# The first layer's norms and similarity sums, on tiles whose partitions hold shares of 4 to 16 batches

## What was changed

The tiles that the first stage works on hold other elements. Batches are taken in blocks of 4, 4, 8, 8, 8, 8, 8 and 16. In a block of n batches the block's n*128 rows of x are dealt out so that partition p holds n rows following one another, and tile j holds the j-th of each: each tile has 128/n partitions of each batch, and a batch's norm sums over 128/n partitions and all n tiles. The sums over batches and features don't depend on how rows are dealt. The squares of a block's tiles are added up elementwise (VectorE for the first 8 batches, GpSimd for the others); four small fp32 matmuls against `part_of` sum over the partitions of each batch, and give n columns per 128 nodes with nodes on partitions. VectorE caps and inverts these, ScalarE takes the root and widens each column to 128/n columns, and four fp32 matmuls against the identity turn the result into one factor tile, which serves all n tiles of the block. The rounding of the squares, their remainders and the per-batch row matmuls are gone. All 64 tiles lie in memory at once; the ring's 32 places are loaded once more, with the last 32 batches in their usual layout, for the next stage.

In the diff the removed lines of functions that the listing above shows are cut; the constants add `part_of` (n columns, ones where a partition belongs to a batch of a block of n), made on GpSimd with three fills and six selects.

```diff
...
+    def normalise(self, dve, i, x, by, factors):
+        dve.wait_ge(self.scale_ready, factors)
         if i >= 4:
             dve.wait_ge(self.hi_ready, i - 3)
-        self.nc.vector.tensor_tensor(self.xn[:, i % 4, :], x, self.scale[:], ALU.mult).then_inc(self.normed, 1)
+        self.nc.vector.tensor_tensor(self.xn[:, i % 4, :], x, by[:], ALU.mult).then_inc(self.normed, 1)
...
...
+class Block:
+
+    def __init__(self, g, first, size):
+        self.g, self.first, self.size, self.last = g, first, size, first + size
+        self.parts = P // size
+        self.sums_at, self.invert_at, self.root_at, self.spread_at = (
+            (first - 6, first - 4, first - 3, first - 3) if g > 1 else (0, 1, 2, 2))
+
+def blocks_of(sizes):
+    ends = [sum(sizes[:g + 1]) for g in range(len(sizes))]
+    return [Block(g, end - size, size) for g, (end, size) in enumerate(zip(ends, sizes))]
+
+class Norms:
+
+    def __init__(self, nc, s, sb, sem, sq, acc, wide, banks, blocks):
+        self.nc, self.s, self.sq, self.acc, self.wide, self.banks, self.blocks = nc, s, sq, acc, wide, banks, blocks
+        self.block_of = {j: block for block in blocks for j in range(block.first, block.last)}
+        self.n2, self.inv2 = sb("n_n2", [P, CH * 16]), sb("n_inv2", [P, CH * 16])
+        self.n2_ok, self.capped, self.inverted, self.rooted = (
+            sem(n) for n in ("n2_ok", "n_capped", "n_inverted", "n_rooted"))
+    def adds(self, j, since=0):
+        return sum(min(max(j - b.first, 1 if j >= b.first else 0), b.size - 1)
+                   for b in self.blocks if since <= b.first <= j)
+    def add(self, vector, j, added, since=0):
+        block = self.block_of[j]
+        acc = self.acc[:, block.g % 2, :]
+        k = j - block.first
+        one = self.sq(j - 1) if k == 1 else acc
+        return vector.tensor_tensor(acc, one, self.sq(j), ALU.add).then_inc(added, 1)
+    def columns(self, block):
+        return self.banks[block.g % 2][:, 0:CH * block.size]
+    def sums(self, pe, block):
+        n = block.size
+        for c in range(CH):
+            mm = self.nc.tensor.matmul(self.columns(block)[:, c * n:(c + 1) * n],
+                                       self.acc[:, block.g % 2, c * P:(c + 1) * P], self.s.part_of[n][:],
+                                       start=True, stop=True)
+        mm.then_inc(self.n2_ok, 1)
+    def invert(self, dve, block):
+        w = CH * block.size
+        dve.wait_ge(self.n2_ok, block.g + 1)
+        self.nc.vector.tensor_scalar(self.n2[:, 0:w], self.columns(block), NORM_EPS * NORM_EPS, None,
+                                     ALU.max).then_inc(self.capped, 1)
+        dve.wait_ge(self.capped, block.g + 1)
+        if block.g:
+            dve.wait_ge(self.rooted, block.g)
+        self.nc.vector.reciprocal(self.inv2[:, 0:w], self.n2[:, 0:w]).then_inc(self.inverted, 1)
+    def take_root(self, act, block, scale_ready):
+        act.wait_ge(self.inverted, block.g + 1)
+        if block.g:
+            act.wait_ge(scale_ready, block.g)
+        self.nc.scalar.activation(self.wide.rearrange("p (a o) -> p a o", o=block.parts),
+                                  along(self.inv2[:, 0:CH * block.size], block.parts), ACT.Sqrt).then_inc(self.rooted, 1)
+    def spread(self, pe, block, scale_ready):
+        pe.wait_ge(self.rooted, block.g + 1)
+        for c in range(CH):
+            mm = self.nc.tensor.matmul(self.banks[block.g % 2][:, c * P:(c + 1) * P],
+                                       self.wide[:, c * P:(c + 1) * P], self.s.ident[:], start=True, stop=True)
+        mm.then_inc(scale_ready, 1)
 
 
 def first_similarity(nc, s, sb, sem, x, xr, banks, consts, small):
 
     nb = x.shape[0]
...
+    blocks = blocks_of((4, 4, 8, 8, 8, 8, 8, 16))
+    by_vector = 8
+    flat = x.rearrange("b l n -> (b l) n")
     xv = x.rearrange("b l n -> l b n")
...
+    low_tiles, high_tiles = s.place("x_low", 0, (AFTER_WEIGHTS, N)), s.place("x_high", AFTER_RING, (nb - RING - AFTER_WEIGHTS, N))
+    ring_tiles = s.place("x_ring", AFTER_WEIGHTS, (RING, N))
+    sq, acc = s.place("sq", EXTRA, (8, N)), s.place("acc", SPARE, (2, N))
+    wide = s.place("wide", SPARE + 2, (N,))
+    def tiles(i, k):
+        for of, since in ((high_tiles, RING + AFTER_WEIGHTS), (low_tiles, RING), (ring_tiles, 0)):
+            if i >= since:
+                return of[:, i - since:i - since + k, :]
+    tile = lambda i: tiles(i, 1).rearrange("p a n -> p (a n)")
+    sums = Sums(nc, s, sem, banks[:6], None)
+    norms = Norms(nc, s, sb, sem, lambda j: sq[:, j % 8, :], acc, wide[:], banks[6:8], blocks)
+    block_of = norms.block_of
+    loads = [(i, 1) for i in range(8)] + [(i, 2) for i in range(8, nb, 2)]
+    load_of = {i + k: n for n, (i, w) in enumerate(loads) for k in range(w)}
+    loaded = [sem(f"x_loaded{k}") for k in range(len(loads))]
+    ahead = [sem(f"x_ahead{k}") for k in range(8)]
+    squared, added_v, added_p = sem("squared"), sem("added_v"), sem("added_p")
     load_small, exponentials, shape_small, gates = small_inputs(nc, s, sb, sem, *small)
     fill, shape = consts
+    square_at = {j: -1 if j < 10 else int((j - 10) * 0.78) for j in range(nb)}
+    on_vector = lambda j: j < by_vector
+    def summed(eng, j):
+        if on_vector(j):
+            eng.wait_ge(added_v, norms.adds(j))
+        else:
+            eng.wait_ge(added_p, norms.adds(j, by_vector))
 
     def sync(sp):
-        for p in range(nb // 2):
+        for n, (i, k) in enumerate(loads):
+            block = block_of[i]
+            rows = flat[block.first * P:block.last * P, :].rearrange("(p j) n -> p j n", j=block.size)
+            sp.dma_start(tiles(i, k), rows[:, i - block.first:i - block.first + k, :]).then_inc(loaded[n], 16)
+        load_small(sp)
+        for p in range(RING // 2):
+            sp.wait_ge(sums.normed, 2 * p + 2)
             if p >= 8:
...
+                sp.wait_ge(ahead[p % 8], 16)
+            sp.dma_start(xr[:, 2 * p:2 * p + 2, :], xv[:, nb - RING + 2 * p:nb - RING + 2 * p + 2, :]).then_inc(ahead[p % 8], 16)
+        for k in range(8):
+            sp.wait_ge(ahead[k], 32)
 
     def scalar(act):
         def square(j):
...
+            act.wait_ge(loaded[load_of[j]], 16)
+            if j >= 8:
+                summed(act, j - 8)
+            nc.scalar.activation(sq[:, j % 8, :], tile(j), ACT.Square).then_inc(squared, 1)
+        act.wait_ge(s.shaped, 1)
+        nc.scalar.activation(warm[:], s.ident[:, 0:1], ACT.Sqrt)
+        for j in range(nb):
+            if square_at[j] < 0:
+                square(j)
+            if j == 5:
+                norms.take_root(act, blocks[0], sums.scale_ready)
+        for i in range(nb):
+            sums.high_part(act, i)
+            for block in blocks[1:]:
+                if block.root_at == i:
+                    norms.take_root(act, block, sums.scale_ready)
             for j in range(nb):
-                if (add_at[j] - 2 if j != 4 else -9) == i:
+                if square_at[j] == i:
                     square(j)
         exponentials(act)
 
+    def add(eng, vector, j, added):
+        block = block_of[j]
+        eng.wait_ge(squared, j + 1)
+        if j - block.first == 1:
+            if block.g >= 2:
+                eng.wait_ge(norms.n2_ok, block.g - 1)
+        else:
+            summed(eng, j - 1)
+        norms.add(vector, j, added)
     def gpsimd(pool):
         fill(pool)
...
+        for j in range(by_vector, nb):
+            if j > block_of[j].first:
+                add(pool, nc.gpsimd, j, added_p)
 
     def vector(dve):
...
         shape(dve)
...
+        for j in (1, 2, 3, 5):
+            add(dve, nc.vector, j, added_v)
+        norms.invert(dve, blocks[0])
+        for j in (6, 7):
+            add(dve, nc.vector, j, added_v)
+        for i in range(nb):
+            block = block_of[i]
+            sums.normalise(dve, i, tile(i), norms.banks[block.g % 2], block.g + 1)
+            if i:
                 sums.low_part(dve, i - 1)
...
+            for block in blocks[1:]:
+                if block.invert_at == i:
+                    norms.invert(dve, block)
             if i == nb // 2:
                 shape_small(dve)
         sums.low_part(dve, nb - 1)
         gates(dve)
 
     def tensor(pe):
...
+        def block_sums(block):
+            summed(pe, block.last - 1)
+            if block.g >= 2:
+                pe.wait_ge(sums.normed, blocks[block.g - 2].last)
+            norms.sums(pe, block)
+        def spread(block):
+            norms.spread(pe, block, sums.scale_ready)
+        pe.wait_ge(s.parted, 3)
+        block_sums(blocks[0])
+        spread(blocks[0])
+        for i in range(nb):
+            sums.squares(pe, i)
+            for block in blocks[1:]:
+                if block.sums_at == i:
+                    block_sums(block)
+                if block.spread_at == i:
+                    spread(block)
+            sums.crosses(pe, i)
+    warm = sb("warm", [P, 1])
```

(38 more changed lines are left out.)

## The program it belongs to

```python
def _ada_gcn(xn, weight, bias):                 # xn = transpose(x, (2, 0, 1)): [N=512, B=64, L=128]
    N, B, L = xn.shape
    x_norm = xn / jnp.maximum(jnp.linalg.norm(xn, axis=-1, keepdims=True), 1e-12)
    mean_sim = jnp.einsum('nbl,mbl->nm', x_norm, x_norm) / B
    k = max(int(N * 0.3), 1)
    _, idx = jax.lax.top_k(mean_sim, k + 1)
    ...
    A = jnp.where(mask, mean_sim, jnp.zeros((), mean_sim.dtype))
    deg = A.sum(axis=0)
    dinv = jnp.where(deg > 0, jax.lax.rsqrt(deg), jnp.zeros((), deg.dtype))
    An = dinv[:, None] * A * dinv[None, :]
    xw = jnp.einsum('nbl,lo->nbo', xn, weight)
    out = jnp.einsum('sd,sbl->dbl', An, xw) + bias
    return out
```

## Where the time went without the edit

| | before |
|---|---|
| median of three runs | 1619.61 us |
| the profiled execution's own time | 1617.73 us |
| its span | 1616.0 us |
| first stage: PE busy from 20 to 140 us | 106.06 of 120 us |
| first stage: DVE busy from 20 to 140 us | 97.51 of 120 us |
| first stage: ACT busy from 20 to 140 us | 89.00 of 120 us |
| first stage: POOL busy from 20 to 140 us | 70.25 of 120 us |
| PE busy from 155 to 180 us | 24.92 of 25 us |
| reciprocals (L346), 128x128, x36 | 33.0 us, mean 933 ns |
| granted clock of PE from 20 to 140 us | 0.99 |

### Profiler output for the unedited kernel

The page is one execution under the profiler, slowest core; times in us unless marked ns, Lnnn a source line. Parts: engine busy times, 40 slices in busy tenths (PEclk is TensorE's granted clock), DMA queues, the critical chain, the costliest instruction groups (busy, mean ns, idle before and its releaser), DMA issues. The chain is left out here.

```text
span 1616.0 us, 27742 instructions
## 1 busy us (share of the span) xinstructions
PE 1500.0 (93%) x7736; PEld 1250.9 (77%) x7736; DVE 1226.0 (76%) x3087; ACT 928.5 (57%) x1653; POOL 553.2 (34%) x751
## 2 busy tenths in 40 slices
PE   6899899689999999999999999999999963999996
PEld 4677787568888888888888888877887962777774
DVE  5788799746766676666767666756776997899997
ACT  7776465234565555665555655565433960777775
POOL 6554001011333312333223333122200000999996
PEclk9999999799999999999999999999999985999998
DMA  6320294321121211212211212013440100344443
GB/s 223 105 92 1 107 404 186 104 66 47 53 78 65 78 44 47 78 65 78 72 46 52 78 65 78 31 68 118 156 133 13 33 0 2 123 143 144 145 145 106
DMA packets 80642, 148.23 MB, mean 92 GB/s; under 512 B 8460, under 2 KB 8588, under 8 KB 80588
## 3 DMA queue, kind: packets, MB, share of 16 engines
q1 hardware_dynamic: 80588, 147.56, 26.4%
HBM read 97.06 MB, written 50.46 MB: 91 GB/s over the span
## 5 line engine op out<-in xcount | busy, mean ns | idle before, releaser
L765 POOL TENSOR_TENSOR rs_a<-ve_a,neghalf 128x1 f32<-128x1 f32 x64 | 35.1, 548 | 398.1 <-DVE nm_a L759 398.1
L1037 PE MATMUL bank<-wov,ht_hi 128*128 128x512 f32 x512 | 161.7, 397 | 0.4 <-DVE y_lo L1428 0.4
L1428 DVE TENSOR_TENSOR y_lo<-bank,y_hi 128x512 fp32r<-128x512 f32 x128 | 84.4, 689 | 94.2 <-ACT y_hi L1176 94.1
L242 PE MATMUL bank<-xn_lo,xn_hi 128*128 128x512 f32 (+1 forms) x640 | 145.1, 357 | 5.6 <-DVE xn_lo L219 5.2
L214 ACT ACTIVATE xn_hi<-xn 128x512 fp32r<-128x512 f32 x128 | 80.6, 630 | 107.8 <-DVE xn L207 106.4
L1176 ACT ACTIVATE y_hi<-bank 128x512 fp32r<-128x512 f32 x128 | 72.3, 590 | 118.0 <-PE bank L1010 113.4
L1239 ACT ACTIVATE xo<-xo,nb_b,rs_b 128x512 f32<-128x512 f32 x64 | 52.1, 815 | 134.5 <-POOL nb_b L767 134.5
L1864 POOL TENSOR_TENSOR xw_lo<-xres,xw_hi 128x512 fp32r<-128x512 f32 x64 | 83.0, 1297 | 125.4 <-ACT xw_hi L1825 125.4
L242 PEld LDWEIGHTS bank<-xn_lo,xn_hi 128*128 128x128 f32 x640 | 100.6, 190 | 22.3 <-DVE xn_lo L219 12.9
L233 PEld LDWEIGHTS bank<-xn_hi 128*128 128x128 f32 x512 | 95.1, 191 | 23.6 <-ACT xn_hi L214 7.2
L1010 PE MATMUL bank<-ht_hi,u_lang 128*128 128x512 f32 x320 | 110.3, 393 | 0.1
(11 more groups left out here) (229 smaller groups left out, 4516.0 us busy)
## 6 DMA issues: line engine op xcount, KB each, us to landing
xr<-in_x SPq DMA_DIRECT2D x32, 512.0 KB, 3.3
xw_dram<-stage SPq DMA_DIRECT2D x64, 256.0 KB, 5.9
stage<-xw_dram SPq DMA_DIRECT2D x64, 256.0 KB, 2.8
stage<-in_x SPq DMA_DIRECT2D x64, 256.0 KB, 2.7
between<-xo SPq DMA_DIRECT2D x64, 256.0 KB, 2.0
xres<-between SPq DMA_DIRECT2D x32, 512.0 KB, 3.6
xin<-between SPq DMA_DIRECT2D x64, 256.0 KB, 2.7
out<-xo SPq DMA_DIRECT2D x64, 256.0 KB, 2.0
```

The source lines that it names most:

```text
L242: mm = self.nc.tensor.matmul(out, h[:, c * P:(c + 1) * P], l[:, a:b], start=(i == 0 and c != 1), stop=False, skip_group_check=True)
L1037: mm = nc.tensor.matmul(yp[i % 2][:], ht[a][:, c, i, :], wov[b][:, c, :], start=(c == 0 and n == 0), stop=(c == CH - 1 and n == 2))
L1428: nc.vector.tensor_tensor(lo, full, hi.bitcast(F32), ALU.subtract).then_inc(done, 1)
```

## On the chip

The edit saved 3.1% of the run time.

| | before | after |
|---|---|---|
| median | 1619.59 us | 1570.76 us (1570.42 to 1571.14) |
| span of the profiled execution | 1616.0 us | 1569.3 us |
| first row of the next stage on VectorE | 189.10 us | 141.45 us |

The ratio is 0.9694, with a 95% interval of 0.9678 to 0.9711: 48.8 us faster. The prediction said 58 us. Nearly all of it lies where the change acts: the next stage's first copy of a bank starts 47.7 us earlier, and behind it 1427 us follow in the one kernel (1616.0 - 189.1) and 1428 us in the other (1569.3 - 141.45).

The account below looks back on a forecast made before the run. VectorE was to bound the first stage for 42 batches, then TensorE: 13 + 82 + 34 + 1 = 130 us against 188, a gain of 58 us, giving 1562 us, between 1549 and 1579 us.

Parts of the forecast that it names:

- The start: Opening of the first stage: without long reciprocals, second rounding and two row halves, first normalised tile at about 13 us.
- The first 42 batches: First stage while GpSimd adds: VectorE sets the pace at 1.95 us per batch with gaps, 82 us.
- the remainder: VectorE's second piece per batch, after 0.66 us to normalise: estimated at 1.2 us beside a busier GpSimd.
- the 50 additions: GpSimd in the first stage: replace 64 subtractions of 1.39 us, costed at 1.4 us, through by about batch 42 of 64.
- has room: TensorE in the first stage: claimed to have room for the new small fp32 matmuls of eight blocks.
- The last 22 batches: End of the first stage: 22 batches at TensorE's 1.55 us each, 34 us.
- The way to end slower: First stage: GpSimd's additions and VectorE's remainders exclude each other, over 2.8 us for 42 batches; stage ends 192 us, 1624 us; slower 0.03.
- The second load of 8 MB: DMA: 8 MB loaded a second time, claimed to be off the path.

## Afterwards

### Why the prediction was right in direction and range, and 9 us too fast

The prediction read the first stage as the only place that matters, and forecast 1562 us (1549 to 1579 us); the kernel took 1570.76 us, 48.8 us less than the 1619.59 us before.

**The main cause.** The kernel is faster because TensorE, the first limit of that stage, no longer does three 512-column matmuls per batch for the norms, and because VectorE, which stood close behind it, was relieved of its long reciprocals in the same change. Put back alone into the new kernel as matmuls of zeros, the three cost 36.3 us of the 48.8 us (1607.08 us). Left out alone of the old kernel, 21 of 24 of them, they brought only 10.9 us (1608.82 us), since VectorE was then busy for 19.94 of 20 us. Reciprocals cut to 16 of 128 columns alone brought 3.5 us (1616.26 us), and the two cuts together 22.0 us (1598.02 us), more than their sum.

The 27 us between the old kernel with both cuts and the new one were not taken apart by a run. 7.0 us of them lie in the start: TensorE's first matmul of the sums began at 15.87 us in the new kernel, at 22.84 us in that one and at 22.67 us in the old one. For the rest the rows point to ScalarE, which no longer rounds the squares: in the kernel with both cuts VectorE's remainders waited 8.0 us for ScalarE between 60 and 140 us. That ScalarE's relief is worth this much is not shown.

**The start, forecast at about 13 us to the first normalised tile.** It was 14.47 us, against 20.73 us before. Right in kind, 1.5 us too short.

**The first 42 batches, forecast at 1.95 us each by VectorE's pace, 82 us. This step failed.** They took 89.8 us, 2.14 us each, and this is most of the miss. VectorE's pieces held: the remainder was put at 1.2 us beside a busier GpSimd and took 1.13 us, the multiplication took 0.67 us, 1.8 us together. What the sum left out was GpSimd's end time and what its additions do to the others. The prediction wrote of the 50 additions "which I cost at the same 1.4 us", and only asked that they be through by batch 42. They took 1.50 us each in the mean, each starts behind the one before, and with the waits for squares they ran from 14.47 to 104.26 us, 1.80 us per addition; TensorE took the last block's sums 0.06 us later, in batch 42.

In the new kernel TensorE did not stand idle at that point. It had lost its time earlier: 0.62 and 0.71 us in waits for GpSimd's additions, 3.51 us behind VectorE's six small instructions for the adjacency's weights, three of which took 1.17 to 1.37 us instead of 0.23 to 0.29 us beside GpSimd, and then a stretch at the lower clock (granted clock 0.50 from 86 to 89 us). With the additions cut to 64 of 512 columns all of these were gone, and the kernel took 1564.03 us, 6.7 us less. Moving only VectorE's six small instructions out of GpSimd's busy time removed the pause of 3.51 us and gained nothing (1571.51 us): TensorE then waited 3.25 us for GpSimd's last addition, and ran at a granted clock of 0.50 behind that wait. So the chain of additions held the stage by itself once the other pause was gone; how the 6.7 us divide between the chain's end and VectorE's lengthening was not measured.

**TensorE "has room" for the small fp32 matmuls, which were put at nothing. This was wrong too.** Four matmuls of 4 to 16 columns show as eight. Those of 16 columns delayed the next batch's matmuls by 0.94 us (103.73 to 106.24 us from one batch's first group to the next, against 1.57 us without), and the four of 128 columns that make the factor tile by 0.89 us (94.98 to 97.44 us). Seven blocks at 1.83 us are 12.8 us, by estimate, on an engine that was busy 58.67 of 60 us from 20 to 80 us. Six of the blocks fall into the first 42 batches: 42 times 1.57 us and six times 1.83 us are 77 us of TensorE's own work there, before any pause and any stretch at the lower clock, so TensorE was as near the limit as VectorE. The last block's sums and factor tile fall behind it, which is why the last stretch took 36.0 us (104.3 to 140.3 us) and not 34 us.

**The last 22 batches at TensorE's 1.55 us.** The pace was right: 1.57 us, with TensorE busy for 20.00 of 20 us.

**The way to end slower,** GpSimd and VectorE shutting each other out up to 2.8 us per batch, was the right pair of engines with too high a price: 89.8 us over 42 batches are 2.14 us. Its end of the stage at 192 us does not follow from its own price either: 13 us, 42 times 2.8 us and 34 us make 165 us, and the 27 us of stalls that it needs besides had no row behind them.

**The second load of 8 MB,** forecast off the path, was: DMA was busy at a share of 1.0 until 60 us and idle from 80 us on, 60 us before the next stage began.

### What to carry to other kernels

Where two engines are both nearly full, relief of one alone says little of what it is worth: here nearly the same matmuls were worth 10.9 us with the other engines still loaded and 36.3 us with them relieved. Cost a chain on a helper engine by its end time against the slot that needs it, with the durations it has beside a busy neighbour, and not by its share of the span. A pause of the limiting engine in a trace is a loss only if nothing later would have made it wait anyway; take its cause away and see whether another wait comes in its place.

### What the runs showed of the hardware

GpSimd and VectorE lengthened each other where both worked from SBUF, VectorE on two operands there. A remainder of 128x512 took 0.69 us with GpSimd idle and 1.13 us in the mean beside its additions, an addition 1.27 us at its shortest and 1.52 us in the mean beside the remainders, and a small 128x128 instruction 0.28 us or 1.37 us; the multiplication with one operand from a bank took 0.67 us in both cases. The Trainium skill says in SBUF — State Buffer, section Who interferes with whom: a VectorE instruction with two SBUF inputs contends with a GpSimd instruction that reads SBUF. The trace agrees, and it shows a cost on both sides. Two operands are not the whole condition: a 128x128 cast, with a single operand in SBUF, took 1.17 us beside the additions and 0.23 us in the kernel before.

The width of a tiny matmul hardly counted. Eight of 8 columns and eight of 16 both kept the weight load busy for 0.97 us in all at full clock. Eight of 4 columns took 1.78 us in the start, when TensorE had done little before, and so did eight of 16 columns behind the pause of 3.25 us. Behind the pause of 3.51 us the granted clock was 0.50 from 86 to 89 us, and the five matmuls of a batch then took 2.0 us instead of 1.16 us, so they ran at the lower of the two levels, 1.2 GHz.

A reciprocal on VectorE grew by 6.25 ns per column: 128x16 took 0.233 us, 128x128 0.933 us. A multiplication of 128x512, four times as wide, took 0.67 us. Inverting 16 to 64 columns per block instead of 512 per turn was VectorE's largest relief by busy time: the 36 long reciprocals took 33.0 us in all.
